# A third bank for scores, side work in one bank, and value products at full width

**Profiler page.** The page is one execution under the profiler, slowest core; times in us unless marked ns, Lnnn a source line. Parts: engine busy times, 40 slices in busy tenths (PEclk is TensorE's granted clock), DMA queues, the critical chain, the costliest instruction groups (busy, mean ns, idle before and its releaser), DMA issues.

```text
span 671.0 us, 14234 instructions
## 1 busy us (share of the span) xinstructions
PE 569.9 (85%) x5186; PEld 238.5 (36%) x5186; DVE 486.8 (73%) x1652; ACT 399.0 (59%) x913; POOL 247.0 (37%) x424
## 2 busy tenths in 40 slices
PE   4003799799999999999689999999679999999975
PEld 2001333233333443443223443443223444334334
DVE  3672988688888877878558877778558878888213
ACT  3010167467677668667456668668456667676851
POOL 6253484122212245585302245585302233212123
PEclk9555989799999999999979999999979999999995
DMA  8421222010101001120201011130201011100001
GB/s 178 122 96 72 61 61 72 28 47 2 46 10 40 14 34 33 47 80 30 82 13 71 13 62 33 62 91 26 82 18 71 10 64 34 68 8 2 3 1 31
DMA packets 17845, 32.15 MB, mean 48 GB/s; under 512 B 1744, under 2 KB 12656, under 8 KB 16048
## 3 DMA queue, kind: packets, MB, share of 16 engines
q1 hardware_dynamic: 16992, 30.41, 14.1%
q10 hardware_dynamic: 784, 0.84, 0.6%
HBM read 19.32 MB, written 7.34 MB: 40 GB/s over the span
## 4 chain that ended last, share of the span: by engine, by line
PE 69%; DMA 11%; DVE 8%; ACT 7%; SPq 2%; issue 2%; POOL 1%; ACTq 0%; DVEq 0%
PE bank L951 23%; PE bank L998 20%; PE bank L1006 15%; DMA qg<-top_partsT 5%; ACT probs L668 4%; PE bank L878 3%; PE bank L929 2%; DVE masked L848 2%; PE bank L872 2%; DMA rot<-rot 2%; PE bank L914 2%; DMA kg<-scratch_k 2%; DVE top_lo L853 2%; DMA scratch_q<-qk_parts 1%; ACT xn L595 1%
## 5 line engine op out<-in xcount | busy, mean ns | idle before, releaser
L668 ACT ACTIVATE probs<-bank 128x512 f32<-128x512 f32 (+3 forms) x768 | 337.8, 491 | 178.7 <-PE bank L998 176.1
L848 DVE CUSTOM_DVE_ANT_0 masked<-bank,causal 128x256 bf16<-128x256 f32 (+3 forms) x512 | 228.4, 485 | 99.5 <-PE bank L1006 97.8
L1006 PE MATMUL bank<-kg,qg 125*128 125x512 bf16 (+3 forms) x768 | 247.0, 335 | 48.9 <-DMA kg<-scratch_k 44.3
L998 PE MATMUL bank<-qg,kg 128*128 128x512 bf16 (+3 forms) x768 | 244.8, 334 | 27.5 <-DMA qg<-top_partsT 24.1
L951 PE MATMUL bank<-probs,vg 128*32 128x256 f32 (+3 forms) x3072 | 204.8, 339 | 3.4 <-ACT ctxT L638 1.1
L561 POOL TENSOR_SCALAR_AFFINE_SELECT probs<-probs 128x512 f32<-128x512 f32 x128 | 81.3, 635 | 289.6 <-ACT probs L668 289.6
L853 DVE TENSOR_REDUCE top_lo<-bank 128x1 f32<-128x512 f32 x256 | 163.5, 683 | 28.9 <-PE bank L1006 28.8
L998 PEld LDWEIGHTS bank<-qg,kg 128*128 128x128 bf16 x768 | 72.3, 98 | 166.3 <-ACT probs L668 105.9
L1006 PEld LDWEIGHTS bank<-kg,qg 125*128 125x128 bf16 x768 | 76.0, 99 | 90.4 <-issue 48.8
L951 PEld LDWEIGHTS bank<-probs,vg 128*32 128x32 f32 x3072 | 60.7, 108 | 126.6 <-issue 96.8
L848 DVE DVE_READ_ACCUMULATOR2_ANT top<- 128x1 f32 x512 | 41.6, 81 | 0.0
(11 more groups left out here) (65 smaller groups left out, 364.6 us busy)
## 6 DMA issues: line engine op xcount, KB each, us to landing
qg<-scratch_q SPq DMA_DIRECT2D x16, 576.0 KB
kg<-scratch_k SPq DMA_DIRECT2D x24, 192.0 KB
rot<-rot SPq DMA_DIRECT2D x32, 128.0 KB, 2.4
scratch_k<-qk_parts SPq DMA_DIRECT2D x8, 384.0 KB, 2.6
scratch_q<-qk_parts SPq DMA_DIRECT2D x8, 384.0 KB, 2.8
turn<-in_tables SPq DMA_DIRECT2D x4, 512.0 KB
qg<-top_partsT SPq DMA_DIRECT2D x128, 3.0 KB
kg<-scratch_k SPq DMA_DIRECT2D x24, 48.0 KB
```

The source lines that it names most:

```text
L668: nc.scalar.activation(probs[u % P_RING][:, j, 0:width(t)], bank[score_bank(e)[0]][:, 0:width(t)], ACT.Exp, scale=SCALE).then_inc(exp_done, 1)
L848: nc.vector.tensor_tensor_reduce(masked[:, m % M_RING, 0:w], bank[MAX_BANK + m % M_RING][:, 0:w], causal[:, CHUNK - w:CHUNK], 1.0, LOWEST, ...
L998: nc.tensor.matmul(bank[sbank][:, 0:w], kg[k][:, jk, P * kt:P * (kt + 1)], qg[k][:, j, q0:q0 + w], start=True, stop=True).then_inc(scores, 1)
L1006: nc.tensor.matmul(bank[MAX_BANK + m % M_RING][:, 0:mw], qg[k1][0:MAX_ROW, j, P * T:P * (T + 1)], kg[k1][0:MAX_ROW, jk, key:key + mw], sta ...
```

**Timings so far.**

| what | value |
|---|---|
| time, median of 3 (lowest to highest) | 674.9 us (672.5 to 675.25) |
| span of the profiled execution | 671.0 us |
| TensorE matmul busy | 569.9 us (85%) |
| VectorE busy | 486.8 us (73%) |
| ScalarE busy | 399.0 us (59%) |
| GpSimd busy | 247.0 us (37%) |
| chain that ended last, TensorE's share | 69% |
| chain: max-row DMA (qg<-top_partsT) | 5% |
| granted TensorE clock, 150 to 600 us | 0.98 |

**Task.**

```
scores = jnp.einsum('bhqd,bhkd->bhqk', q, k) / jnp.sqrt(jnp.float32(D_K))
scores = jnp.where(causal, scores, -jnp.inf)
attn = softmax(scores, axis=-1)
ctx = jnp.einsum('bhqk,bhkd->bhqd', attn, v)
ctx = ctx.transpose(0, 2, 1, 3).reshape(B, S, D_MODEL)
return ctx @ Wo.T + bo
...
x = x + attn_a(layernorm(x)); x = x + ffn(layernorm(x))
x = x + attn_b(layernorm(x)); x = x + ffn(layernorm(x))
```

**Change tried.** The ring of score banks has three banks in place of two. The bank that was kept for the transposes (T_BANK) is gone: they share X_BANK with the side work, and one record of who left the bank last serves both. The side work is placed at other steps, so that no side use falls on a step with a transpose. VectorE finishes a context after the second row of maxima of a step (j == 1) and no longer after the fourth. The value products of a step are issued once, at full width, at the end of TensorE's step behind the transposes and the side work, where before each half followed two heads.

```diff
@@ -63,7 +40,7 @@
 VW = 32
 
 BUFS = 3
-S_RING = 2
+S_RING = 3
 M_RING = 3
 P_RING = 4
 
@@ -138,10 +115,14 @@
 place_side(-1, None, 0, 3, (), (5, 7, 9, 11))
 for _b in range(BATCH):
     _first, _second = PER_BATCH * _b + 1, PER_BATCH * _b
-    place_side(GPB * (_b + 1), 0, 1, _first, (0, 1, 5, 6), (10, 11, 12, 15))
-    place_side(GPB * (_b + 1), 0, 1, _second, (7, 8, 13, 14), (18, 19, 20, 22))
-    place_side(GPL + GPB * (_b + 1), 1, None, _first, (0, 1, 6, 8), ())
-    place_side(GPL + GPB * (_b + 1), 1, None, _second, (5, 7, 11, 12) if _b == 0 else (4, 5, 9, 10), ())
+    place_side(GPB * (_b + 1), 0, 1, _first, (0, 2, 6, 7), (12, 14, 16, 17))
+    place_side(GPB * (_b + 1), 0, 1, _second, (4, 5, 9, 11), (18, 19, 21, 23))
+    place_side(GPL + GPB * (_b + 1), 1, None, _first, (0, 2, 6, 7) if _b == 0 else (0, 1, 6, 8), ())
+    place_side(GPL + GPB * (_b + 1), 1, None, _second, (4, 5, 9, 11) if _b == 0 else (4, 5, 9, 10), ())
+
+
+PARTS_AT, CTX_AT = (8, 1), (10, 3)
+assert not any(u % NSTEP in PARTS_AT + CTX_AT for u in SIDE if u >= 0 and u < GROUPS * NSTEP)
 
 QUANTISE = NSTEP
 SIDE[QUANTISE + 4] = ("ab", None, None)
@@ -215,8 +196,8 @@
 
 
         bank = [ctx.enter_context(nc.psum_tensor(f"bank{i}", [P, CHUNK], F32)) for i in range(8)]
-        MAX_BANK, S_BANK, O_BANK, X_BANK, T_BANK = 0, M_RING, 5, 6, 7
-        assert S_RING == 2 and J % S_RING == 0
+        MAX_BANK, S_BANK, O_BANK, X_BANK = 0, M_RING, 6, 7
+        assert S_RING == 3 and PER % S_RING == 0
         HEAD_BANK = {"q": (0, 1), "k": (2, 3), "v": (4, 5), "ln_T": (6, 7)}
 
 
@@ -285,7 +266,7 @@
             if n < 0:
                 return S_BANK + e % S_RING, e - S_RING
             ring = S_RING + M_RING
-            return (S_BANK, S_BANK + 1, *range(MAX_BANK, S_BANK))[n % ring], (e - S_RING if n < S_RING else e - ring)
+            return (*range(S_BANK, O_BANK), *range(MAX_BANK, S_BANK))[n % ring], (e - S_RING if n < S_RING else e - ring)
 
         def group(G):
 
@@ -772,14 +753,14 @@
                 if G > 0:
 
                     dve.wait_ge(max_rows[c], G * 16 * J)
-                nc.vector.tensor_copy(top_partsT[c][:, :], bank[T_BANK][0:J * PARTS, 0:CHUNK // 2].bitcast(BF16)) \
+                nc.vector.tensor_copy(top_partsT[c][:, :], bank[X_BANK][0:J * PARTS, 0:CHUNK // 2].bitcast(BF16)) \
                     .then_inc(partsT_done, 1)
 
             def finish_ctx(G, c):
 
                 l, b, g, n, k = group(G)
                 E = halves(G, c)
-                psum = bank[T_BANK][:, :].rearrange("p (t j e) -> p t j e", t=CT, j=J)
+                psum = bank[X_BANK][:, :].rearrange("p (t j e) -> p t j e", t=CT, j=J)
                 dve.wait_ge(ctx_psum, E)
                 nc.vector.tensor_scalar(den[:, c, 0, :].rearrange("p (t j) -> p t j", t=CT), psum[:, :, :, HEAD],
                                         SOFTMAX_EPS[l], None, ALU.add).then_inc(den_done, 1)
@@ -853,7 +834,11 @@
                                 nc.vector.tensor_reduce(dst[:, T, j:j + 1], bank[MAX_BANK + m % M_RING][:, 0:w], AX.X,
                                                         ALU.max).then_inc(max_done, 1)
                         side(u, j)
-                    if N > 0 and t == (4 if N < GROUPS else 3):
+                        if N > 0 and t == 4 and N < GROUPS and j == 1:
+                            finish_ctx(N - 1, 0)
+                        if t == 11 and 0 <= N < GROUPS and j == 1:
+                            finish_ctx(N, 1)
+                    if t == 3 and N == GROUPS:
                         finish_ctx(N - 1, 0)
                     if t == 7 and N + 1 < GROUPS:
 
@@ -861,8 +846,6 @@
                         dve.wait_ge(max_done, (N + 1) * PER + (t + 1) * J)
                         nc.vector.tensor_tensor(top[k][:, CT:KT, :], top[k][:, CT:KT, :], top_lo[k][:, CT:KT, :], ALU.max) \
                             .then_inc(top_done, 1)
-                    if t == 11 and 0 <= N < GROUPS:
-                        finish_ctx(N, 1)
 
 
         @block.tensor
@@ -916,7 +899,7 @@
 
             def transpose_parts(G, c):
                 pe.wait_ge(parts_done, halves(G, c))
-                flat = bank[T_BANK][0:J * PARTS, 0:CHUNK // 2].bitcast(BF16)
+                flat = bank[X_BANK][0:J * PARTS, 0:CHUNK // 2].bitcast(BF16)
                 for t in range(CT):
                     ins = nc.tensor.transpose(flat[:, P * t:P * (t + 1)],
                                               top_parts[c][:, t, :, :].rearrange("p j a -> p (j a)"), ident16[:, :])
@@ -926,17 +909,16 @@
             def transpose_ctx(G, c):
                 pe.wait_ge(ctx_evac, halves(G, c))
                 for t in range(CT):
-                    ins = nc.tensor.transpose(bank[T_BANK][:, P * t:P * (t + 1)], ctxT[c][:, P * t:P * (t + 1)], ident[:, :])
+                    ins = nc.tensor.transpose(bank[X_BANK][:, P * t:P * (t + 1)], ctxT[c][:, P * t:P * (t + 1)], ident[:, :])
                 ins.then_inc(ctx_psum, 1)
                 return attn_done, halves(G, c)
 
-            def product(u, half):
+            def product(u):
 
 
                 G, t = divmod(u, NSTEP)
                 c, kt = STEPS[t]
-                w = width(t) // 2
-                q0, p0 = CHUNK - width(t) + half * w, half * w
+                w = width(t)
                 if t == 0:
                     pe.wait_ge(vg_ready, G + 1)
                 if t == C_STEPS[c][0] and u > 0:
@@ -948,11 +930,9 @@
                     pe.wait_ge(exp_done, (u + 1) * J)
                 for j in range(J):
                     jk = 0 if G < GPL else j
-                    ins = nc.tensor.matmul(bank[O_BANK][VW * j:VW * (j + 1), q0:q0 + w], vg[G % BUFS][:, kt, jk, :],
-                                           probs[u % P_RING][:, j, p0:p0 + w], start=(t == C_STEPS[c][0] and half == 0),
-                                           stop=(t == C_STEPS[c][-1] and half == 1))
-                if half == 1:
-                    ins.then_inc(pv_done, 1)
+                    ins = nc.tensor.matmul(bank[O_BANK][VW * j:VW * (j + 1), CHUNK - w:CHUNK], vg[G % BUFS][:, kt, jk, :],
+                                           probs[u % P_RING][:, j, 0:w], start=(t == C_STEPS[c][0]), stop=(t == C_STEPS[c][-1]))
+                ins.then_inc(pv_done, 1)
 
 
             pe.wait_ge(ident_ready, 1)
@@ -967,7 +947,6 @@
             pe.wait_ge(ident_ready, 2)
 
             x_left = {X_BANK: (xnT_done[0], PER_BATCH), MAX_BANK: (max_done, GROUPS * PER)}
-            t_left = (xnT_done[0], PER_BATCH)
 
             for N in range(-1, GROUPS + 1):
                 for t in range(NSTEP if N < GROUPS else TAIL_STEPS):
@@ -1005,17 +984,19 @@
                                 pe.wait_ge(max_done, m - M_RING + 1)
                             nc.tensor.matmul(bank[MAX_BANK + m % M_RING][:, 0:mw], qg[k1][0:MAX_ROW, j, P * T:P * (T + 1)],
                                              kg[k1][0:MAX_ROW, jk, key:key + mw], start=True, stop=True).then_inc(max_scores, 1)
-                        if j % 2 == 1 and PV_LAG <= u < GROUPS * NSTEP + PV_LAG:
-                            product(u - PV_LAG, j // 2)
-                    for at, G, cc, transpose in ((1, N, 0, transpose_parts), (3, N - 1, 0, transpose_ctx),
-                                                 (8, N + 1, 1, transpose_parts), (10, N, 1, transpose_ctx)):
+                    if N == GROUPS and u < GROUPS * NSTEP + PV_LAG:
+                        product(u - PV_LAG)
+                    for at, G, cc, transpose in ((PARTS_AT[1], N, 0, transpose_parts), (CTX_AT[1], N - 1, 0, transpose_ctx),
+                                                 (PARTS_AT[0], N + 1, 1, transpose_parts), (CTX_AT[0], N, 1, transpose_ctx)):
                         if t == at and 0 <= G < GROUPS:
-                            pe.wait_ge(*t_left)
-                            t_left = transpose(G, cc)
+                            pe.wait_ge(*x_left[X_BANK])
+                            x_left[X_BANK] = transpose(G, cc)
                     if u in SIDE:
                         b = side_bank(u)
                         pe.wait_ge(*x_left[b])
                         x_left[b] = use(*SIDE[u], b)
+                    if PV_LAG <= u < GROUPS * NSTEP:
+                        product(u - PV_LAG)
 
 
 def _tables():
```

**Effect.** The edit cost 1.3% of the run time.

The changed kernel takes 682.43 us (median of 4, 680.91 to 687.72) against 673.7 us of the kernel before (median of 4, 671.58 to 675.25). The ratio is 1.0134, with a 95% interval of 1.0097 to 1.0171: it is slower, by 8.7 us. The profiled execution of it has a span of 681.2 us.

A forecast was written before the change was run, and what follows sets the result against it. TensorE was taken to bound the kernel where the change acts, VectorE next. Gains of 20 us (groups without side work) and 3 (with), losses of 6 (stalls) and 2 (late max rows): 674.9 - 23 + 8 = 659.9, about 660 us, range 645 to 674.

The forecast's parts named there:

- side groups counted as a gain: The five groups with side work: 3 us of gain in all, though the one bank makes TensorE wait before the value products.
- its way to the other side: Shared bank stalls TensorE over 1 us at several steps per group; 16 groups at 1.5 us, 682 us; slower 0.10.
- The size of the gain from width: Value products on TensorE: one change fewer saves about 0.23 us of a 3.09 us step, 2.0 us per group without side work.
- VectorE alone: Steps with narrow value products: VectorE, through its rows of maxima, would set the pace and most of the 0.23 us is lost.
- The third score bank does little: Ring of score banks: the third bank does little beside the saving from one change fewer per step; no size given.
- The long stalls: Two stalls of about 10 us: the last spill, one step later, makes gains ahead be waited out, about 3 us each, 6 us.
- The 2 us for late max rows in ordinary groups: Start of an ordinary group: max rows may come late, as the 0.41 us copy still stands at step 9; 2 us lost.

**Why the prediction was wrong.**

The forecast was 660 us, faster; the measured time is 682.43 us against 673.7, slower by a ratio of 1.0134.

**The main cause.** The change put the value products behind the transposes and the side work of their step, which now share one bank. These had to wait for VectorE or ScalarE, and TensorE issues its matmuls in order, so value products that waited for nothing stood still with them. In groups 4 and 5 TensorE waited 9.6 us ahead of side work and transposes; before the change it had no such wait. With the value products moved in front and nothing else changed, these waits were 0.7 us, and the kernel took 666.99 us in place of 682.43: 15.4 us, more than the whole loss of 8.7. The Trainium skill, "TensorE: Matmul & The Clock Gate", section "Step-by-step: what each phase is for", says that matmuls stay in program order and that only weight loads are pulled ahead. The trace agrees: at 230.76 us a value product starts behind a transpose that had waited 0.99 us.

**The step that failed: side groups counted as a gain.** The prediction took 3 us of gain for the five groups with side work, although it said that the one bank would make TensorE wait there ahead of the value products. They grew instead, from 39.0, 38.9, 38.8, 38.9 and 37.1 us to 43.2, 43.0, 43.1, 43.0 and 41.4, by 20.9 us together (from one group's first max-score product to the next's). With the value products in front they came back to within 2.7 us of before. In the spans of the two profiled executions the two stalls cost 4.7 us, where 6 were taken, and all the rest gained about 15, where 20 were taken less 2 for late max rows: so nearly the whole miss is this term. The prediction also named this mechanism as its way to the other side, transposes behind VectorE and value products behind them, at 1.5 us in all 16 groups and 682 us. That the time came out so is luck in part: groups without side work had no wait ahead of their transposes and lost nothing, and those with it lost 4.2 us each.

**The shared bank and the new placement had their part.** Only 3.0 of the 9.6 us were waits for data, and these were for the bank as well. In 4.4 us a transpose waited until the side work had left the one bank, or side work until a transpose had left it, and in 2.2 us side work waited until the side work before it had left it. Another kernel had one full-width product last too, but the old placement and a bank of their own for the transposes: there these waits came to 1.2 us in the same two groups, and moving the product in front was worth 5.6 us (698.59 to 692.99) in place of 15.4. So the shared bank and the new placement make most of the waits, and the order decides whether they are paid for. Those two kernels have two score banks in place of three. How much is due to the shared bank and how much to the placement was not run apart, nor was the earlier finish of the contexts.

**The size of the gain from width.** The prediction took 0.23 us per step and 2.0 us per group without side work. Such a group went from 31.0 to 29.7 us, 1.3 us. A full step did shorten as forecast, from 3.09 us (two rounds) to 2.84 with the products ahead (197.69 to 200.53 us). In the narrower steps TensorE then waited, for the exponentials of ScalarE as well as the row maxima of VectorE, and the prediction had VectorE alone. The direction was right, the term too large: by the distances from start to start these waits came to about 0.9 us for each of the two engines in such a group, and before the change to none. In whole kernels, full width ahead of the side work took 666.99 us and two halves with the same three banks 679.08.

**"The third score bank does little."** Wrong. With two banks, the full-width product ahead of the side work took 692.99 us against 672.65, and a quiet group 32.5 us. Four heads in a row run TensorE into the bank that ScalarE still reads: the third score product came 0.47 us after its neighbour in place of 0.22. With three banks it is 29.8 us. With halves instead, three banks give 31.0, the time of two. So the bank is not a gain but what makes the wide product one. (The kernels with three banks also have the shared bank and the new placement, neither of which made a wait in a quiet group.) The Trainium skill, "Perfetto Trace Analysis", section "Optimization Strategy", says that a gap that repeats on the engine that should be saturated can mean that SBUF or PSUM lacks room for the next tile, the number of buffers among the reasons. The trace agrees with it here: in a quiet group the weight loads of the score products waited 26 times for ScalarE's exponentials, 13.1 us in all, and 16 times and 6.0 us with three banks.

**The long stalls.** The prediction added 6 us, 3 for each. The groups with the stall grew from 40.9 to 42.4 and from 41.1 to 44.2 us, 4.7 together, so the size was about right. The spill went out 21.3 us after the group's first max-score product instead of 19.3 (321.68 from 300.4, and 317.58 from 298.3). But the spill's step does not carry the placement's price: it alone took 675.92 us against 673.48, while the whole new placement, put into the kernel before, took 683.87 against 672.65. The rest of that lies in the groups with side work, and in one load that was issued 14.1 us later in group 9, behind which a swap took 10.23 us. How the rest divides between these two was not run. Whether the stall ends with the max rows or with the load in front of them was not tested either; both are waited for at that point.

**The 2 us for late max rows in ordinary groups** did not appear: in quiet groups the last step took 1.8 us in both kernels.

**What to carry to other kernels.**

Put work that is ready ahead of work that has to wait, on an engine that issues in order: here the same instructions in another order were worth 15.4 us of 682. What such an order is worth hangs on the waits that it meets: with the transposes in a bank of their own and the side work at its old steps it was worth 5.6. When small pieces are joined into one, look at what the pieces had kept apart; the joined value product needed a third score bank, and without it the kernel lost 20 us. A reader one step behind its writer, or behind the last user of its bank, costs a wait unless something ready stands between them: one wait for a copy of ScalarE was 1.19 us without the value products in between and 0.19 with them. Moving work also moves its transfers: a load left 14.1 us later because swaps had come to stand ahead of it in the queue.

**What the runs showed that was not expected.**

- Leaving one change of kind in a full step (score products to value products and back) out saved 0.25 us on TensorE (3.09 to 2.84 us), with the same columns streamed.
- A swap of 128 KB, issued behind a 576 KB load and its key rows, landed after 10.23 us; the median of its kind in that stretch was 2.6 us. In the changed kernel the longest near this load was 9.0 us, with the products ahead 11.6.
- Less busy time went with more time: matmul busy fell by 35.8 us (569.9 to 534.1) and the span rose by 10.2. Of the fall some 8 us are not real, by an estimate: 48 score products have no record, and where such a one is missing, as at 184.4 us, the trace shows TensorE idle for 0.16 us.
